# State-space stage: states ahead of the tokens in a chunk's rows, wide raw step sizes, states turned by transposes

## The diff under test

The 128 rows of a chunk are now 16 carried states and then 112 tokens. The carried states lie in partitions 0 to 31 of the turned tile, so `turn_state` uses four transposes instead of four matmuls with the identity. The raw step sizes are made by seven matmuls of 448 columns, copied by ScalarE and turned by four transposes, all in step 1; they and what follows from them have 128 rows, of which the first 16 are overwritten by memsets. B and C are projected right behind x, and z last; z has the bank that it shares with the output, B and C that of the former z. The bias matmuls are issued ahead of `project_out`, those of B and C in four of 448 columns instead of eight of 224. Of the set-up, the clears and the copies of the patterns are made on GpSimd, and the first tokens are loaded behind five small clears. The diff, cut:

```diff
+CARRY, TOKENS = slice(0, STATE), slice(STATE, P)
...
-            sp.wait_ge(S["const_ready"], 1)
+            sp.wait_ge(S["taps_cleared"], 5)
             load_taps(0, 0)
-            load_taps(1, 1)
             store_parts(0, 0)
+            sp.wait_ge(S["tiles_ready"], 12)
             load_parts(0, 0, 0)
             load_parts(0, 0, 1)
+            load_taps(1, 1)
             images(sp, body)
...
+            def biases(b, n):
+                after(pe, "g_moved", step_of(b, n))
+                for d in range(DIRS):
+                    pe.matmul(PS[INNER * d:INNER * d + INNER, 0, 0:CH], bias_rows[:, INNER * d:INNER * d + INNER], ones[:, :], start=True, stop=False)
+                for q in range(QUAD):
+                    pe.matmul(PS[C * q:C * q + C, 1, 0:CH], bias_rows[:, P + C * q:P + C * q + C], side[:, :], start=True, stop=False)
+
             def project_x(b, u, n):
-                N = step_of(b, n)
-                after(pe, "g_moved", N)
                 if place(n) == 0:
                     v, B1 = image_half(u, n), b + n // NB
                     after(pe, f"taps_loaded{v}", (B1 - v) * (8 * TAPS) + 16 * TAPS)
                 for d in range(DIRS):
-                    pe.matmul(PS[INNER * d:INNER * d + INNER, 0, 0:CH], bias_rows[:, INNER * d:INNER * d + INNER], ones[:, :], start=True, stop=False)
-                for d in range(DIRS):
                     mm = pe.matmul(PS[INNER * d:INNER * d + INNER, 0, 0:CH], w_x[:, d, :], moving(b, u, n, d, 0, CB), start=False, stop=True)
                 mm.then_inc(S["x_ready"], 1)
 
             def project_z(b, u, n):
+                after(pe, "out_moved", step_of(b, n) - 2)
                 for d in range(DIRS):
-                    mm = pe.matmul(PS[INNER * d:INNER * d + INNER, 1, 0:CH], cst[:, at["proj_z"]][:, d * INNER:(d + 1) * INNER],
+                    mm = pe.matmul(PS[INNER * d:INNER * d + INNER, 2, 0:CH], cst[:, at["proj_z"]][:, d * INNER:(d + 1) * INNER],
                                    moving(b, u, n, d, 0, CB), start=True, stop=True)
                 mm.then_inc(S["z_ready"], 1)
 
             def project_bc(b, u, n):
-                N = step_of(b, n)
-                after(pe, "out_moved", N - 2)
                 for part in range(2):
                     cols = slice(part * 2 * CHUNK, (part + 1) * 2 * CHUNK)
-                    for q in range(QUAD):
-                        pe.matmul(PS[C * q:C * q + C, 2, cols], bias_rows[:, P + C * q:P + C * q + C], side[:, cols], start=True, stop=False)
                     for pair in range(2):
                         for d in range(DIRS):
                             q = pair * DIRS + d
-                            mm = pe.matmul(PS[C * q:C * q + C, 2, cols], w_bc[:, d, part, :],
-                                           moving(b, u, n, d, 2 * pair, 2), start=False, stop=True)
+                            mm = pe.matmul(PS[C * q:C * q + C, 1, cols], w_bc[:, d, part, :],
+                                           moving(b, u, n, d, 2 * pair, 2), start=False, stop=part == 1)
                 mm.then_inc(S["bc_ready"], 1)
 
...
-                    mm = pe.transpose(PS[0:CHUNK, 3, r * P:(r + 1) * P], xs[:, place(n), r, 0:CHUNK], cst[:, at["ident"]])
+                    mm = pe.transpose(PS[:, 3, r * P:(r + 1) * P], xs[:, place(n), r, :], cst[:, at["ident"]])
                 mm.then_inc(S["turned"], 1)
...
-                after(pe, "g_begun" if pair else "z_done", step_of(b, n) + 1)
+                if pair:
+                    after(pe, "g_begun", step_of(b, n) + 1)
...
-                    mm = pe.matmul(PS[P - C:P, 3, r * P:(r + 1) * P], xs[:, place(n), r, P - C:P], cst[:, at["ident"]], start=True, stop=True)
+                    mm = pe.transpose(PS[0:C, 3, r * P:(r + 1) * P], xs[:, place(n), r, 0:C], cst[:, at["ident"]])
                 mm.then_inc(S["st_ready"], 1)
...
-            def project_out(b, n):
+            def project_out(b, n, ahead):
                 N = step_of(b, n)
+                after(pe, "z_done", N + ahead)
                 after(pe, "gated", N + 1)
                 after(pe, "squared", N + 1)
                 after(pe, "out_moved", N)
...
-            def raw_steps(b, u, part, first, count):
-                if part == 0 and first == 0:
-                    after(pe, f"taps_loaded{u}", (b - u) * (8 * TAPS) + 16 * TAPS)
-                for c in range(first, first + count):
-                    mm = pe.matmul(PS[0:CHUNK, SET_BANK, c * DH:(c + 1) * DH],
-                                   taps[u][:, (part * RAW_CHUNKS + c) * CHUNK:(part * RAW_CHUNKS + c + 1) * CHUNK], cst[:, at["dt"]],
-                                   start=True, stop=True)
-                if first + count == RAW_CHUNKS:
-                    mm.then_inc(S["raw_ready"], 1)
+            def raw_rows(b, u):
+                after(pe, f"taps_loaded{u}", (b - u) * (8 * TAPS) + 16 * TAPS)
+                for k in range(NB):
+                    side, q = divmod(k, QUAD)
+                    mm = pe.matmul(PS[C * q:C * q + C, SET_BANK, 0:CH], cst[:, at["dt"]][:, C * side:C * side + C], taps[u][:, k * CH:(k + 1) * CH],
+                                   start=side == 0, stop=side == 1 or q + QUAD >= NB)
+                mm.then_inc(S["rows_ready"], 1)
+
+            def turn_raw(b):
+                after(pe, "rows_moved", b + 1)
+                for j in range(CB):
+                    mm = pe.transpose(PS[:, SET_BANK, j * P:(j + 1) * P], raw_row[:, j * CHUNK:j * CHUNK + P], cst[:, at["ident"]])
+                mm.then_inc(S["raw_ready"], 1)
 
...
-                    if not first_of_all:
-                        project_out(b, n - 1)
                     outputs(b, u, n, 1)
                     exponents(b, u, n, 3)
+                    if live(n + 2):
+                        biases(b, n + 2)
+                    if not first_of_all:
+                        project_out(b, n - 1, 3 if live(n + 1) else 2)
                     if live(n + 1):
                         turn_state(b, u, n + 1)
                     if live(n + 2):
                         project_x(b, u, n + 2)
-                        project_z(b, u, n + 2)
-                    if more and n in (0, 1):
-                        raw_steps(b + 1, 1 - u, n, 0, RAW_CHUNKS // 2)
+                        project_bc(b, u, n + 2)
+                    if more and n == 1:
+                        raw_rows(b + 1, 1 - u)
                     if more and n == 4:
                         sums(b + 1)
                     if more and n == 5:
@@ -2058,35 +2068,40 @@
                     if live(n + 1):
                         exponents(b, u, n + 1, 0)
                     if live(n + 2):
-                        project_bc(b, u, n + 2)
-                    if more and n in (0, 1):
-                        raw_steps(b + 1, 1 - u, n, RAW_CHUNKS // 2, RAW_CHUNKS - RAW_CHUNKS // 2)
+                        project_z(b, u, n + 2)
+                    if more and n == 1:
+                        turn_raw(b + 1)
                     outputs(b, u, n, 3)
...
+            def rows_move(b):
+                after(act, "rows_ready", b + 1)
+                act.activation(raw_row[:, STATE:STATE + CH], PS[:, SET_BANK, 0:CH], ACT.Copy).then_inc(S["rows_moved"], 1)
+
...
+                        tanh_of(b, n + 2, "bc", tanh_bc, 1)
+                    if more and n == 1:
+                        rows_move(b + 1)
                     if live(n + 1):
                         exps(b, n + 1, 0)
                     if more and n == 4:
                         sums_move(b + 1)
                     if live(n + 2):
-                        tanh_of(b, n + 2, "z", tanh_z, 1)
-                        tanh_of(b, n + 2, "bc", tanh_bc, 2)
+                        tanh_of(b, n + 2, "z", tanh_z, 2)
...
+            patterns = ex[:, :].rearrange("p s d h l -> p (s d h l)")
+            for u in range(2):
+                pool.memset(taps[u][:, 0:PAD], 0.0).then_inc(S["taps_cleared"], 1)
+                pool.memset(taps[u][:, T:T + PAD], 0.0).then_inc(S["taps_cleared"], 1)
+            pool.memset(raw_row[:, CARRY], 0.0).then_inc(S["taps_cleared"], 1)
+            pool.memset(xs[:, :, :, CARRY], 0.0).then_inc(S["tiles_ready"], 1)
+            pool.memset(ones[:, :], 1.0).then_inc(S["tiles_ready"], 1)
+            pool.memset(xe[:, :, :], 0.0).then_inc(S["tiles_ready"], 1)
+            pool.wait_ge(S["const_loaded"], 32)
+            pool.tensor_copy(side[:, :], patterns[:, wide_at["side"]]).then_inc(S["tiles_ready"], 1)
+            for s in range(2):
+                for d in range(DIRS):
+                    pool.tensor_copy(mov[:, s, d], patterns[:, wide_at[f"mov{d}"]].unsqueeze(1).to_broadcast([P, CB, CH])).then_inc(S["tiles_ready"], 1)
+                    pool.tensor_copy(stat[:, s, d], patterns[:, wide_at["stat"]].unsqueeze(1).to_broadcast([P, CB, P])).then_inc(S["tiles_ready"], 1)
+
...
-                for s in range(2):
```

(89 more changed lines are left out.)

83 lines of the change are left out of this document (42 added, 41 removed).

## What the kernel has to compute

```python
def _mamba3(x, in_proj, conv_w, conv_b, A_log, dt_bias, D, norm_w, out_proj):
    b, l, _ = x.shape                                   # 16, 3136, 32
    zxbcdt = x @ in_proj                                # 64 + (64 + 16 + 16) + 4 columns
    z, xbc, dt = jnp.split(zxbcdt, [D_INNER, D_INNER + CONV_DIM], axis=-1)
    xp = jnp.pad(xbc, ((0, 0), (K - 1, 0), (0, 0)))
    conv = sum((xp[:, i:i + l, :] * conv_w[:, i] for i in range(K))) + conv_b
    xbc = jax.nn.silu(conv)
    xh, Bm, Cm = jnp.split(xbc, [D_INNER, D_INNER + D_STATE], axis=-1)
    xh = xh.reshape(b, l, NHEADS, HEADDIM)
    dt = jax.nn.softplus(dt + dt_bias)
    A = -jnp.exp(A_log)
    y = _ssd(xh, dt, A, Bm, Cm) + xh * D[None, None, :, None]   # scan over chunks with carried states
    yg = y.reshape(b, l, D_INNER) * jax.nn.silu(z)
    yn = yg * jax.lax.rsqrt(jnp.mean(yg * yg, -1, keepdims=True) + EPS) * norm_w
    return yn @ out_proj
h_f = _mamba3(x, ...fwd)                                # forward in time
h_b = _mamba3(x[:, ::-1, :], ...bwd)[:, ::-1, :]        # backward in time
t = t + h_f + h_b
```

## The kernel as it stood

| | us |
|---|---|
| median of 3 runs | 6176.41 |
| lowest and highest run | 6167.55, 6183.33 |
| the profiled execution, its own time | 6170.84 |
| its span in the trace | 6169.0 |
| PE (TensorE matmul) busy | 5207.9 (84%) |
| DVE (VectorE) busy | 4412.7 (72%) |
| ACT (ScalarE) busy | 2889.5 (47%) |
| POOL (GpSimd) busy | 300.5 (5%) |

### Its profile

The page is one execution under the profiler, slowest core; times in us unless marked ns, Lnnn a source line. Parts: engine busy times, 40 slices in busy tenths (PEclk is TensorE's granted clock), DMA queues, the critical chain, the costliest instruction groups (busy, mean ns, idle before and its releaser), DMA issues. The chain is left out here.

```text
span 6169.0 us, 119837 instructions
## 1 busy us (share of the span) xinstructions
PE 5207.9 (84%) x44569; PEld 2494.3 (40%) x44569; DVE 4412.7 (72%) x7258; ACT 2889.5 (47%) x4576; POOL 300.5 (5%) x129
## 2 busy tenths in 40 slices
PE   4766757766999999999999967969999999997698
PEld 2454436431233323332233234435555555554344
DVE  7788874566788777887778438748777677775576
ACT  1333334430667666666666730045555555555200
POOL 0222200000000000000000020000000000000100
PEclk7888888985999999999999989979999999998799
DMA  1000000143000000000000020021111111112201
GB/s 49 2 2 2 2 3 32 54 107 86 12 14 14 15 21 22 15 14 15 21 22 14 6 59 0 1 76 34 27 39 26 35 33 27 34 27 50 63 0 42
DMA packets 59158, 172.43 MB, mean 28 GB/s; under 512 B 33024, under 2 KB 37120, under 8 KB 51968
## 3 DMA queue, kind: packets, MB, share of 16 engines
q1 hardware_dynamic: 57680, 158.08, 10.0%
q10 hardware_dynamic: 912, 6.69, 0.5%
HBM read 96.95 MB, written 67.57 MB: 27 GB/s over the span
## 5 line engine op out<-in xcount | busy, mean ns | idle before, releaser
L955 DVE TENSOR_REDUCE attn_block_max<-PS 128x1 f32<-128x448 f32 x2800 | 1549.3, 617 | 344.7 <-PE PS L857 340.3
L941 ACT ACTIVATE attn_probs<-PS,attn_sigma 128x896 f32<-128x896 f32 (+1 forms) x1456 | 1348.1, 975 | 653.0 <-PE PS L888 642.7
L857 PE MATMUL PS<-attn_keys,attn_queries 96*128 96x448 f16 x2800 | 1011.0, 368 | 74.1 <-DMA attn_queries<-queries_d 60.8
L888 PE MATMUL PS<-attn_queries,attn_keys 98*128 98x448 f16 x2800 | 957.5, 357 | 38.1 <-ACT attn_probs L941 31.3
L902 PE MATMUL PS<-attn_probs,attn_values 128*32 128x448 f32 x5600 | 756.3, 556 | 2.3 <-ACT attn_probs L941 2.3
L857 PEld LDWEIGHTS PS<-attn_keys,attn_queries 96*128 96x128 f16 x2800 | 272.8, 97 | 906.7 <-DVE attn_block_max L955 711.1
L2104 ACT ACTIVATE mamba_ex<-PS 128x448 f32<-128x448 f32 x896 | 438.0, 543 | 366.9 <-PE PS L1967 364.9
L2307 DVE TENSOR_TENSOR mamba_mix<-mamba_ex,mamba_gs 128x896 f32<-128x896 f32 x448 | 486.4, 1086 | 30.1 <-DVE mamba_xs L2286 13.9
L396 PE MATMUL PS<-ffn_xe,ffn_const 128*128 128x448 f32 x896 | 419.9, 552 | 21.4 <-DVE ffn_xe L533 20.2
L888 PEld LDWEIGHTS PS<-attn_queries,attn_keys 98*128 98x128 f16 x2800 | 261.8, 98 | 277.3 <-ACT attn_probs L941 138.3
L533 DVE TENSOR_TENSOR ffn_xe<-N,PS 128x448 f32<-128x448 f32 x448 | 266.7, 618 | 102.5 <-PE PS L387 80.0
(11 more groups left out here) (288 smaller groups left out, 7513.4 us busy)
## 6 DMA issues: line engine op xcount, KB each, us to landing
mamba_taps<-tokens_d SPq DMA_DIRECT2D x64, 392.0 KB, 6.8
out_d<-mamba_out SPq DMA_DIRECT2D x32, 392.0 KB
mamba_add_val<-out_d SPq DMA_DIRECT2D x16, 784.0 KB, 34.8
attn_keys<-keys_d SPq DMA_DIRECT2D x16, 588.0 KB, 4.9
attn_queries<-queries_d SPq DMA_DIRECT2D x16, 588.0 KB, 7.2
sums_d<-attn_result SPq DMA_DIRECT2D x16, 404.2 KB
values_d<-prep_vt SPq DMA_DIRECT2D x16, 400.0 KB, 4.5
attn_values<-values_d SPq DMA_DIRECT2D x16, 400.0 KB, 7.4
```

The costliest lines, as they stand in the source:

```text
L857: pe.matmul(ring_bank(n)[:, 0:CH], queries[u][0:PARTS, n // NCH * P:(n // NCH + 1) * P], keys[u][0:PARTS, n % NCH * CH:(n % NCH + 1) * CH] ...
L888: mm = pe.matmul(PS[:, 2 * ((s + u) % 2) + k % 2, 0:CH], keys[u][:, k * P:(k + 1) * P], queries[u][:, s // PAIRS * CH:(s // PAIRS + 1) * C ...
L941: act.activation(probs[:, (c + u) % 2, p % 4, 0:n, :], PS[:, bank:bank + n, 0:CH], ACT.Exp, scale=sigma[:, 0:1]).then_inc(probs_ready, 1)
L955: dve.tensor_reduce(block_max[:, n // NCH, n % NCH:n % NCH + 1], ring_bank(n)[:, 0:CH], AX.X, ALU.max).then_inc(ring_used, 1)
```

## A guess before measuring

TensorE and VectorE were taken to limit the state-space stage in turns. Turning 28, raw step sizes 60, order 20 and set-up 28 summed to 136 us saved, so 6040 us, range 5985 to 6105.

## Measured

Change in run time: -2.2%.

The kernel takes 6040.02 us after the change (median of four runs, 6034.42 to 6044.02), against 6175.17 us before (median of four runs beside them, 6167.55 to 6183.33): a ratio of 0.9782, 95% interval 0.9768 to 0.9796. It is 135 us faster; 6040 us had been forecast.

What follows compares the result with a forecast made beforehand.

Steps and rivals of the forecast that it cites:

- Where the limit lies: State-space stage: TensorE and VectorE take turns as the limit; TensorE savings count in four steps of seven.
- The turning of the states: State-space steps: transposes replace matmuls, 0.44 us a step, 49 us over 112 steps, of which 28 us counted.
- The raw step sizes: Steps 0 and 1: 2.4 us an image instead of 6.2, saving 60 us over 16 images, counted in full.
- The order of projections: State-space steps: z last and used a step later, fewer bias matmuls of B and C issued earlier, 20 us saved.
- The set-up: Stage's start: tokens load while VectorE makes fewer constants; 28 us saved of about 45.
- That GpSimd's copies would last longest: Set-up: GpSimd's copies may last longest, so 28 us of about 45 were taken.
- The way to a slower kernel: VectorE limits every step; gating z delays mixes 0.62 us in 112 steps, 69 us: 6245 us; slower 0.05.

## Looking back

### Why the prediction was right, and what its sum left out

The main cause: in the state-space stage TensorE has less to do and stands idle less, and that is what sets the length of five of an image's seven steps. A plain step, one in which no next image is prepared, went from 12.13 to 11.32 us, and TensorE's idle time in it from 0.82 to 0.14 us; step 0, which no longer makes raw step sizes, went from 14.39 to 11.32 us. The kernel gained 135 us (6175 to 6040 us); 102 us of it lie in the steps (1519.4 to 1417.5 us from the first to the last gating sum, which VectorE forms once in each step), 32 us in the set-up of the stage (92.3 to 60.6 us, from its first load to the first gating sum). With the old order of projections, the matmuls that turn the states and the narrow raw step sizes all put back, the steps took 1518.9 us again, so these three make the 102 us, and the new order of a chunk's rows shows no gain of its own.

- Where the limit lies. The prediction said that TensorE and VectorE take turns, and that TensorE's savings count in four steps of seven. Right in kind: steps 2 and 3 took 13.05 and 12.30 us before, 13.09 and 12.30 after, and did not get longer with the old turning either. It was five of seven: step 4 went from 13.89 to 12.70 us.
- The turning of the states, forecast at 0.44 us a step and 28 us. TensorE's time for it fell by 0.47 us, but with the matmuls put back a step was only 0.32 us longer: over five steps of seven 25 us, of which 11.9 us reached the sum of the steps (the kernel took 6056.5 us). Less of each step's saving counted than was said, in more steps. The other half went to the turns of the loop, told of below: each cost 8.0 us with the matmuls and 10.5 with the transposes.
- The raw step sizes, forecast at 2.4 us an image instead of 6.2, and 60 us. The cost was right (2.34 us). With the narrow form alone put back the steps took 48.5 us more and the set-up 9.9 us, together 58; some 11 us of it are for the stationary tiles of 128 instead of 112 columns that the narrow form needs with the new rows (0.37 us in each of two steps of fifteen images). And the value hangs on the rest: with old order and old turning in place, the wide form brought only 11.0 us over the steps of the traced executions, some 21 by the medians, partly because the low clock told of below came more often with it, and partly because the narrow form cost less there: a step with it was 2.63 us over a plain one, against 3.53 with new order and turning. In step 1 this is idle time that the narrow matmuls filled (0.17 us of it left, of 0.80 in a plain step). In step 0 it is not: 0.71 us of idle time were left, and TensorE's busy time rose by 2.72 us where it rises by 3.56 with the rest new. Why is open.
- The order of projections, forecast at 20 us for VectorE's wait for the tanh of z (112.9 us in 57 steps) and for the bias matmuls; the 20 were not worked out from these. With the old order alone put back the kernel took 6049.28 us, with an interval that overlaps that of the changed kernel; the steps took 6.9 us more. The steps that met no stop are together 1.4 us an image longer, 21 us in all; the turns of the loop, at 6.1 instead of 10.5 us, gave 22 us back, and low clocks in steps 0 and 4 took 6. The reason given for this term was weak: the wait for z was back in full (99.2 us in as long a stretch), and a plain step grew by 0.25 us only.
- The set-up, forecast at 28 us, gave 32. The early load brought 13 us of it (with the load put back behind VectorE's constants the set-up took 73.3 us), the wide raw step sizes 10 us, which the prediction had not counted here, and the remaining 9 us were not isolated; without the wide form and with order and turning old, the set-up was 23.5 us shorter than before, under the forecast. VectorE's constants end 20.8 us after the stage's start instead of 30.3. That GpSimd's copies would last longest did not come true: they end 3 us ahead of the first raw step sizes. Beside them VectorE's constants took some 6 us longer than the same instructions before, of which 0.8 us at most were lost.
- What failed is the adding up. The prediction took the parts as independent. Order and turning put back together cost 84 us (6123.7 us), alone 9 and 16 us. In steps without a stop the two cost 4.1 us an image, 61 us in all, alone 1.4 and 1.6 us an image. The other large part is the granted clock, which in the kernel before fell to half behind a stop of TensorE at the start of step 5, in 11 of 15 images, 2.9 us each, some 32 us; with both parts put back it did so in 11 images again. With either part new this did not happen in that step. With the new order the stop itself is gone; with the new turning alone the stop is there and the clock held, and why is open. Nothing of the clock was in the prediction.
- It also left out the turn of the loop, where the program branches back once in two images. At each of its five turns steps 6 and 0 together lost 6.6 us over their usual length before the change and 10.5 us after it: some 20 us given back. These two errors have opposite signs, and that the sum of 136 us came out within 1 us of the 135 measured is in part luck.
- The way to a slower kernel, that the gating of z ahead of the passing of the states would delay every step by 0.62 us, did not show: the plain step fell from 12.13 to 11.32 us, and the gating waited 1.4 us in 61 steps.

Also open are two things: why the new order raises TensorE's busy time in a plain step (10.77 us with the old order, 11.18 with the new) while it takes away idle time, and why turning by matmuls costs a plain step 0.32 us in the new order and 0.56 in the old (11.57 to 12.13).

### What to carry to other kernels

Read what a saving is worth by position in the repeating body: here TensorE's work paid in five steps of seven and not at all in the two that VectorE fills. Do not add up parts that touch the same idle time: put back one by one they cost 9, 16 and 62 us, while two of them together cost 84. What a part costs depends on what stands around it: the same narrow matmuls cost 2.63 us a step in the old order and 3.53 in the new. A long wait is no price: VectorE's wait for z was 1.6 us a step with the old order put back, and yet a plain step was only 0.25 us longer; with the new order VectorE waits elsewhere.

### What the runs showed of the hardware

The granted clock shows two levels in the steps, 1.00 and 0.50, and it fell to half in step 5 behind a stop of TensorE of 1.6 us at its start. The length of the stop did not decide it alone: with the old order and the new turning the stop was 1.60 us in twelve images and 1.48 in three, and the clock fell in that step in none of the 15; with both old it fell in 11 of 15, and with order, turning and raw step sizes all old and the rows new in 5 of 15, at the same stops. In two neighbouring images of the kernel before, with a step 4 of 13.89 us and a stop of 1.60 us in both, it held in one (step 5 took 12.64 us) and fell in the other (15.59). What decides it is open. The page "TensorE: Matmul & The Clock Gate" of the Trainium skill, in "What's actually happening", gives the two states as 1.2 and 2.4 GHz; the two levels of the trace agree with that.

At the turn of the stage's loop TensorE waits for nothing that the profile shows. The first line is of the kernel before, the two below are of the kernel after: first matmuls of the loop's next pass, with the idle time ahead of them.

```profile
4707.47 0.93 PE L1967 MATMUL PS<-mamba_mov,mamba_stat 128*128 128x448 bf16 x2 [3.53 <-issue]
```

```profile
4641.26 0.55 PE L1970 MATMUL PS<-mamba_mov,mamba_stat 128*128 128x448 bf16 x1 [3.59 <-issue]
...
4644.08 0.53 PE L1970 MATMUL PS<-mamba_mov,mamba_stat 128*128 128x448 bf16 x1 [2.27 <-issue]
```

Before it stands still once (2.96 to 3.66 us in the five turns); after, it does so a second time (2.27 to 2.79 us). In both kernels the clock falls to 0.50 there, for 10.2 us before and 13.7 us after, and steps 6 and 0 together take 6.6 and 10.5 us more than usual. The second stop also came in all five turns of the kernel with the late load, which has the same steps. With four matmuls in place of the four transposes of the states, and nothing else changed, it was gone: in steps 6 and 0 at the five turns TensorE had no idle time over 0.1 us but the first stop. The number of instruction blocks fetched does not explain it: from 7 us ahead of the first matmul to 5 us behind it, four blocks of 16 KB come in before the change and four after. That the second stop has to do with where the loop's code lies is argued, not shown. The page "Runtime: NRT & Kernel Launch" of the Trainium skill says in "Instruction fetch mechanics": "Branching breaks sequential prefetch." It speaks of a taken branch that waits for its target to be fetched where that is not at hand; the first stop, at the loop's branch in both kernels, agrees with it, and that it is such a wait no run here shows.

VectorE's short instructions took longer while GpSimd copied: the same cast of 6x256 took 1.65 us beside a copy and 0.28 us after the last one.
